# A fused decoder on one core: in the last third, the second stream runs twelve steps behind the first

## Chip, core and metric

The kernel runs on one core of one Trainium2 chip. The metric is the device time of one execution in microseconds (us). The core's engines each work through a list of their own, in order: PE (matrix products, with PEld for its weight loads), DVE (vector operations), ACT (activations), POOL (the general engine) and SP (here it only issues DMAs). They wait for one another through semaphores.

## The reference

A decoder of four layers works on x of 32 sequences x 64 positions x 128 features, in float32, with a context tensor of the same shape. Each sublayer reads a layer norm of x and adds its result to x. The change lies in the last layer's two attentions:

```
b, t, _ = x.shape                                   # _L3_attn_ref, on layernorm(x)
proj = x @ W_in.T + b_in                            # 128 -> 3072: q, k, v of 16 heads of 64
q = _rope(q, sin, cos)
k = _rope(k, sin, cos)
att = jnp.einsum('bhqd,bhkd->bhqk', q, k) * scale   # causal mask, softmax
y = jnp.einsum('bhqk,bhkd->bhqd', att, v)
return y @ W_out.T + b_out
...
energy = jnp.einsum('nqhd,nkhd->nhqk', q, k)        # _L3_xattn_ref: 16 heads of 8, q from x, k and v from the context
```

After them comes an expert layer of 64 experts. What precedes is three layers of attentions, a quantised feed-forward network and two mixtures of experts.

## The kernel before

**Tiling.** The 2048 tokens are 16 tiles of 128 tokens (two sequences each). The last layer's attentions (called d3) take them in four rounds (`GROUPS`) of four tiles. A round has two streams (`HALVES`), s = 0 and 1, of two tiles each, with their own slices of all buffers (`HALF[s]`). Scores are block-diagonal: two sequences of 64 share 128 partitions.

**Order.** Each engine has its own `program_d3`, a generator that yields at the end of each step. `take_turns` draws one step of each stream in turn until all are done, and what it draws becomes the engine's list. Before the change a loop over the four rounds calls `take_turns` with both streams, so that both stand at the same step on every engine, and round g + 1 begins when both streams have ended round g.

**The steps of a stream's round.** Step 0: DVE adds the gathered expert outputs to x and takes statistics (L2122, L1541, L1545); POOL forms the inverse root (L2418, L2420). Step 1: DVE scales to xn (L1551), PE turns it, ACT copies it to xnT. Steps 2 to 12: `heads8(0)` and, four steps behind it, `heads8(1)`, each for eight of the sixteen heads. `heads8` has eight steps: PE projects q (0), k (1) and v (2), each evicted by ACT (L1407, L1425); PE makes the scores (3), which wait for DVE's turned q and k, and DVE masks them and takes maxima (L1929, L1932), POOL subtracts (L2466), ACT takes exp (L1178); PE turns the probabilities (4); product with v (5), scaled by DVE (L2156); turn of the output (6); output projection (7), added by DVE (L1911). Step 13 ends the second `heads8` and begins the cross attention l3x: context keys, evicted masked (L1188); 14: xn and its turn; 15: v and q; 16 to 22: scores, softmax (L1925, L1927, L1178), product; 23: turn of the output; 24: output projection, added to x_all (L2176).

**Rotary positions.** q and k of a half need, beside each row, the row 32 partitions away. SP copies them within the on-chip memory with four DMAs each (`turn_halves`, L2592) to `halves_turned` (q) and `t_ab` (k). DVE multiplies copy and original by the tables (L2139) and adds them (L2141), six operations of 128x1024 for q and k together. The copies of the second half overwrite the same buffers and so wait until DVE has used the first ones. SP works its list in order: per round first half of stream 0, first half of stream 1, second half of stream 0, second half of stream 1, then, once PE has made both streams' context values, the load of the next round's context (`load_ctxT`).

**Beside it.** In the first round POOL also issues the gathers of expert outputs for the later rounds, two a step. PSUM has eight banks that PE takes in turn; to take one again it waits until the last reader is done. In the earlier stages `rounds` already strings the rounds of a stream together and `padded` fills each round to a fixed number of steps (`ROUND_STEPS`); `behind` puts empty steps in front.

Of the kernel before, what the change touches and what calls it, by code (L numbers as in the profile page):

```python
# [31 lines left out]
HALVES = 2  # L32
# [6 lines left out]
GROUPS = TILES // TPG  # L39
# [37 lines left out]
STAGE = {"l1a": "d1", "l1x": "d1", "l1f": "d1", "l3a": "d3", "l3x": "d3"}  # L77
STREAMS, PAIRS = 4, 2
ROUNDS = {"d1": PAIRS, "d2": PAIRS, "d3": GROUPS}
ROUND_STEPS = {"d1": 36, "d2": 8}  # L80
PICK_STEPS = {"m1": 1, "m2": 2}
SIGNALS = {"d1": {"xn": 8, "var": 5, "rstd": 5, "max": 8, "shift": 8, "exp": 8, "rowgroup": 9, "ready": 2},
           "d2": {"xn": 6, "var": 3, "rstd": 3, "max": 0, "shift": 1, "exp": 1, "rowgroup": 0, "ready": 1},
           "d3": {"xn": 4, "var": 2, "rstd": 2, "max": 4, "shift": 4, "exp": 8, "rowgroup": 3, "ready": 4}}
LAG = 0
GROUPED = {"l1a": 0, "l1x": 1, "l1f": 2, "l3x": 0}
SC64 = 64.0 ** -0.5
N_NORMS = 4
SLOT_TILES1, SLOT_TILES2 = TILES + E1 - 1, 2 * TILES + E2 - 1
# [73 lines left out]
def take_turns(*programs):  # L163


    for _ in zip_longest(*programs):
        pass
# [24 lines left out]
def behind(program, steps):  # L192
    yield from pause(steps)
    yield from program
# [61 lines left out]
def build(nc, io, out, stop=99):  # L256
# [4 lines left out]
    with ExitStack() as ctx:  # L261
# [201 lines left out]
        HALF = [half(s) for s in range(STREAMS)]  # L463
# [94 lines left out]
        def _(pe):  # L558
# [525 lines left out]
            def rounds(program, d, s):  # L1084
                for g in range(ROUNDS[d]):
                    yield from padded(program(g, s, HALF[s]), ROUND_STEPS[d])

# [17 lines left out]
            D_.fill(0, "value_bias", ins)  # L1105
            four_streams(program_d2, "d2", "m2")
            experts("m2", SLOT_TILES2, (("up", "act"),))
            for g in range(GROUPS):
                take_turns(*(program_d3(g, s, HALF[s]) for s in range(HALVES)))

            def gate_turn(q):
                def src(j):
# [63 lines left out]
        def _(act):  # L1176
# [51 lines left out]
            own = Own(act, sig("act_done", 0))  # L1228
# [57 lines left out]
            for g in range(GROUPS // A_GROUPS):  # L1286
                own = Own(act, sig("act_done", 0))
# [3 lines left out]
            own = Own(act, sig("act_done", 0))  # L1291
# [13 lines left out]
            own = Own(act, sig("act_done", 0))  # L1305
# [199 lines left out]
            own = Own(act, sig("act_done", 0))  # L1505
# [2 lines left out]
            four_streams(program_d2, "d2", "m2")  # L1508
            experts(own, "m2", SLOT_TILES2)
            wait_load(act, "sorted_blank")  # L1510
            for g in range(GROUPS):
                take_turns(*(program_d3(own, g, s, HALF[s]) for s in range(HALVES)))


            own = Own(act, sig("act_done", 0))
# [4 lines left out]
            for g in range(PASSES):  # L1520
                own = Own(act, sig("act_done", 0))
# [14 lines left out]
        def _(dve):  # L1536
# [74 lines left out]
            own = Own(dve, sig("dve_done", 0))  # L1611
# [194 lines left out]
            for g in range(GROUPS // A_GROUPS):  # L1806
                own = Own(dve, sig("dve_done", 0))
# [4 lines left out]
            own = Own(dve, sig("dve_done", 0))  # L1812
# [12 lines left out]
            own = Own(dve, sig("dve_done", 0))  # L1825
# [25 lines left out]
            own = Own(dve, sig("dve_done", 0))  # L1851
# [6 lines left out]
            own = Own(dve, sig("dve_done", 0))  # L1858
# [446 lines left out]
            own = Own(dve, sig("dve_done", 0))  # L2305
# [5 lines left out]
            D_.done(own, 0, "value_bias", V.tensor_tensor(C["b3o"], C["b3o"], b[:, 0:P], ALU.add))  # L2311
            four_streams(program_d2, "d2", "m2")
            experts(own, "m2", SLOT_TILES2)
            for g in range(GROUPS):
                take_turns(*(program_d3(own, g, s, HALF[s]) for s in range(HALVES)))


            own = Own(dve, sig("dve_done", 0))
# [78 lines left out]
            for g in range(PASSES):  # L2397
                own = Own(dve, sig("dve_done", 0))
# [12 lines left out]
        def _(pool):  # L2411
# [10 lines left out]
            own = Own(pool, sig("pool_done", 0))  # L2422
# [19 lines left out]
            for g in range(GROUPS // A_GROUPS):  # L2442
                own = Own(pool, sig("pool_done", 0))
# [13 lines left out]
            def program_d(own, d, g, s, W):  # L2457
                def norm(n):
                    root(own, g, "%s_%d" % (d, s), n, W)

                def less_max(k, slot, p):

                    MX = stage(d, "max", s)
                    pool.wait_ge(MX.sem, MX.at(g, k))
                    m = W.mx[:, slot, :].rearrange("p (t h) -> p t h", t=2)
                    own.did(G.tensor_tensor(p, p, bc(m.unsqueeze(3), [P, 2, 4, SEQ]), ALU.subtract), stage(d, "shift", s))  # L2466

                def softmax_heads(name):
                    for n in range(4):
                        less_max(STEP0[name] + n, n % 2, W.soft[:, n % 2, :].rearrange("p (t h k) -> p t h k", t=2, h=4))  # L2470
                        yield


                if d == "d1":
                    norm(0)
                    yield from pause(9)
                    norm(1)
                    yield from pause(3)
                    yield from softmax_heads("l1x")
                    yield from pause(4)  # L2480
                    norm(2)
                    yield
                    norm(3)
                    yield from pause(4)
                    yield from softmax_heads("l1f")
                    yield from pause(4)
                    norm(4)
                    return
                if d == "d2":
                    norm(0)  # L2490
                    yield from pause(4)
                    norm(1)
                    yield from pause(2)
                    norm(2)
                    return

                norm(0)
                yield from pause(2)

                def heads8(hh):  # L2500
                    t = ("l3a", s, hh)
                    yield
                    yield
                    yield
                    for odd in range(2):
                        less_max(2 * hh + odd, odd, step3(W, odd))
                    yield from pause(4)

                yield from in_step(heads8(0), heads8(1), 4)
                norm(1)  # L2510
# [18 lines left out]
            def gather(name, groups, tiles, pace):  # L2529

                if groups[0] == 0:
                    for k in range(tiles - RING, tiles):
                        wait_load(pool, ("slot_y", k % RING), slot_y_load(name, k))
                rows = [rows_of(slot) for slot in slots_of[name]]
                n = 0
                for g in groups:
                    for t in range(TPG * g, TPG * g + TPG):
                        for row, y in zip(rows, (y_first, y_second) if name == "m2" else (y_l1,)):
                            G.indirect_dma_start(y[:, t, :], None, y_dram[0:P * tiles, :], row[t]).then_inc(gathered(t // TPG), 16)
                            n += 1  # L2540
                            if n % pace == 0:
                                yield
# [10 lines left out]
            own = Own(pool, sig("pool_done", 0))  # L2553
# [11 lines left out]
                own.did(G.memset(vbd3[64 * e:64 * e + 64, :, :, 1 - e, :], 0.0), sig("d_vbd3_zero", 1) if e else None)  # L2565
            own.sync()
            take_turns(gather("m2", [0], SLOT_TILES2, 1))
            for g in range(GROUPS):
                streams = [program_d(own, "d3", g, s, HALF[s]) for s in range(HALVES)]
                take_turns(*streams, *([gather("m2", [1, 2, 3], SLOT_TILES2, 2)] if g == 0 else []))  # L2570
            own = Own(pool, sig("pool_done", 0))
            for q in range(GROUPS):
                r = slice(TPG * q, TPG * q + TPG)
# [16 lines left out]
        def _(sp):  # L2590
# [112 lines left out]
                        dma(W.turned[k][r:r + 32, :, :], W.qk3[r ^ 32:(r ^ 32) + 32, k, :, :], ("turned", s, k), 4)  # L2703

            for g in range(GROUPS):
                for hh in range(2):
                    for s in range(HALVES):
                        turn_halves(g, hh, s)
                if g + 1 < GROUPS:
                    for s in range(HALVES):  # L2710
                        D_.take(sp, g, (("l3x", s), "v"))
                    load_ctxT("ctxT_d", g + 1)
# [165 lines left out]
```

How the kernel before makes its waits and increments, by code:

```python
    def sync(self):  # L147
        self.eng.wait_ge(*self.last)
# [91 lines left out]
    def wait_read(self, eng, g, key):  # L240
        reader, k = self.read_no[g, key]
        eng.wait_ge(self.read[reader][self.stream(key)].sem, k)
# [1 line left out]
    def take(self, eng, g, key):  # L244
        eng.wait_ge(self.filled.sem, self.fill_no[g, key])
        return self.bank(g, key)
# [258 lines left out]
        def wait_load(eng, name, g=0, n=1):  # L506
            eng.wait_ge(loaded(name, n).sem, loaded(name, n).at(g, 16 * n - 1))
# [4 lines left out]
        def wait_gathered(eng, name, q):  # L512
            eng.wait_ge(gathered(q), 16 * TPG * {"m1": 1, "m2": 3, "m3": 4}[name])
# [16 lines left out]
        def all_scattered(eng, name, part):  # L531
            rows = {"m1": 0, "m2": TILES}[name] + PICKS[name] * PART_TILES[part].stop
            eng.wait_ge(scattered(), 16 * rows)
# [22 lines left out]
        @block.tensor  # L557
# [26 lines left out]
                def src(j):  # L584
                    pe.wait_ge(xn_sig.sem, xn_sig.at(g, W.T * n + j))
                    if key[0][0] in ("l1m", "l2m"):
                        return xn_keep[:, first_tile(g, key[0][1]) + j, :]
                    return W.xn[:, j, :]
# [14 lines left out]
            wait_load(pe, "consts")  # L603
            wait_load(pe, "wa")
            b = S_.claim(pe, 0, "ct", "dve")
            S_.fill(0, "ct", mm(b[:, 0:TILES], C["tri_bd"], C["fside"]))
            for i in range(2):
                pe.wait_ge(sig("setup_diag", 2).sem, i + 1)
                full(S_, 0, ("ct_rows", i), C["blockones"], t_a[:, i, :], "dve")
                full(S_, 0, ("mask_rows", i), C["blockones"], t_b[:, i, :], "dve")
```

## Time and profile before

| what | value |
|---|---|
| median of 3 runs | 1557.19 us (1553.96 to 1559.49) |
| the profiled execution's own time | 1563.3 us |
| its span, first to last instruction | 1561.5 us |
| mean granted TensorE clock | 0.77 |
| PE / DVE / ACT / POOL busy | 1065.9 / 898.3 / 615.4 / 345.7 us |

The span is of one execution taken with the profiler. Busy time is the sum of an engine's instructions; an engine can be idle because it waits or because its list is done. "Idle before" in a row is the time that the engine stood still in front of the instruction, with what released it. In the stretches, PEclk is the share of full speed that TensorE was granted.

### The profile page before, as it was taken

The numbers are of one execution on the slowest core, as the hardware profiler recorded it, in microseconds if no ns is written. First come the engines' busy times: TensorE is split into PE (matmuls) and PEld (weight loads), VectorE is DVE, ScalarE is ACT, GpSimd is POOL, SyncE is SP. The second block draws the span as 40 slices with busy tenths as digits, with TensorE's granted clock in tenths as the row PEclk, the third lists the DMA queues.
The fourth block names the chain that finished last, engine by engine and source line by source line (L and its number), as shares of the span: only waits on it lengthen the run. The fifth ranks groups of instructions, "written<-read, shape, count | busy, mean of one in ns | idle before, by whom it ended". The sixth has DMA issues, their size and how long they took to land.

```text
span 1561.5 us, 26321 instructions
## 1 busy us (share of the span) xinstructions
PE 1065.9 (68%) x10047; PEld 873.2 (56%) x10047; DVE 898.3 (58%) x2272; ACT 615.4 (39%) x1323; POOL 345.7 (22%) x447
## 2 busy tenths in 40 slices
PE   4635633894888949577576387478778689687652
PEld 2624512863667726477465377366566577575551
DVE  6595777576756666423685211177677576776711
ACT  1533633371634607132221155254545445355120
POOL 2021012041422414201415400432011010111223
PEclk7556565896969959689666599678988789788576
DMA  8000100000000000165100388241120220222053
GB/s 280 14 14 1 27 7 8 2 15 1 1 1 12 19 1 2 57 221 194 32 7 28 114 268 255 80 117 25 40 70 8 55 55 8 55 56 109 11 145 88
DMA packets 84714, 97.63 MB, mean 63 GB/s; under 512 B 19752, under 2 KB 71664, under 8 KB 84336
## 3 DMA queue, kind: packets, MB, share of 16 engines
q1 hardware_dynamic: 80496, 87.56, 19.1%
q0 software_dynamic: 4096, 8.40, 1.8%
q8 instruction: 82, 1.34, 0.4%
q14 instruction: 40, 0.33, 0.1%
HBM read 63.82 MB, written 15.34 MB: 51 GB/s over the span
## 4 chain that ended last, share of the span: by engine, by line
PE 45%; DVE 29%; ACT 7%; DMA 7%; POOL 5%; issue 5%; SPq 1%; DVEq 0%; POOLq 0%; ACTq 0%
PE psum L562 37%; PE psum L566 9%; DMA region_a<-e_dram 4%; DVE region_b L2141 2%; DVE region_b L2139 2%; DVE stats L1541 2%; POOL sorted_dram L2524 1%; ACT L1178 1%; DVE t_ab L2139 1%; DVE region_b L1541 1%; DVE soft L1929 1%; DVE halves_turned L2139 1%; POOL sorted_dram L2582 1%; DVE mx L1932 1%; ACT mT L1188 1%
## 5 line engine op out<-in xcount | busy, mean ns | idle before, releaser
L2466 POOL TENSOR_TENSOR soft<-soft,mx 128x512 f32<-128x512 f32 x64 | 66.7, 1042 | 291.8 <-DVE mx L1932 291.8
L1178 ACT ACTIVATE soft<-soft 128x512 f32<-128x512 f32 (+1 forms) x110 | 67.0, 616 | 132.9 <-POOL soft L2466 111.6
L566 PE MATMUL psum<-consts,xn 128*128 128x128 f32 x88 | 25.8, 403 | 130.8 <-DVE xn L1551 130.7
L562 PE MATMUL psum<-region_b,region_a 128*128 128x128 f32 (+1 forms) x696 | 93.6, 294 | 19.1 <-DMA region_a<-e_dram 18.0
L2418 POOL TENSOR_TENSOR veps<-mv,eps 128x2 f32<-128x2 f32 (+1 forms) x60 | 12.5, 208 | 424.6 <-DVE mv L1545 424.4
L562 PE MATMUL psum<-xnT,wd 128*128 128x256 f32 x312 | 102.3, 483 | 0.0
L1182 ACT ACTIVATE probsT<-psum 128x512 f32<-128x512 f32 (+1 forms) x134 | 71.2, 561 | 73.2 <-PE psum L566 72.6
L562 PEld LDWEIGHTS psum<-region_b,region_a 128*128 128x128 f32 (+1 forms) x696 | 84.6, 204 | 27.2 <-DMA region_a<-e_dram 22.9
L562 PE MATMUL psum<-region_b 64*64 64x64 f32 (+4 forms) x1312 | 64.4, 272 | 50.0 <-DVE region_b L2141 49.5
L566 PEld LDWEIGHTS psum<-consts,xn 128*128 128x128 f32 x88 | 15.0, 171 | 141.0 <-issue 132.1
L566 PE MATMUL psum<-consts,soft 128*128 128x128 f32 (+1 forms) x432 | 71.6, 296 | 31.4 <-DVE soft L1746 14.7
L566 PE MATMUL psum<-consts,region_a 128*128 128x128 f32 x240 | 52.0, 341 | 58.0 <-DVE region_a L1831 24.5
L562 PEld LDWEIGHTS psum<-region_b 64*64 64x64 f32 (+3 forms) x1312 | 54.8, 171 | 57.6 <-issue 55.7
L1182 ACT ACTIVATE xnT<-psum 128x256 f32<-128x256 f32 (+2 forms) x41 | 16.8, 422 | 173.9 <-PE psum L566 173.5
L562 PEld LDWEIGHTS psum<-xnT,wd 128*128 128x128 f32 x312 | 72.5, 246 | 13.7 <-issue 0.7
L2281 DVE COPY region_b<-psum 128x128 f32<-128x128 f32 x58 | 16.9, 292 | 109.2 <-PE psum L562 86.4
L566 PEld LDWEIGHTS psum<-consts,soft 128*128 128x128 f32 (+1 forms) x432 | 49.8, 148 | 48.0 <-issue 30.5
L566 PEld LDWEIGHTS psum<-consts,region_a 128*128 128x128 f32 x240 | 31.9, 162 | 72.4 <-DVE region_a L1831 25.7
L562 PE MATMUL psum<-wd,xnT 128*64 128x256 f32 (+5 forms) x464 | 60.3, 358 | 9.0 <-DVE xnT L1997 9.0
L566 PE MATMUL psum<-consts,region_b 128*128 128x128 f32 (+1 forms) x138 | 36.6, 344 | 42.0 <-DMA region_b<-sorted_dram 34.3
L562 PE MATMUL psum<-mT,t_ab 128*64 128x256 f32 (+1 forms) x576 | 62.6, 358 | 3.0 <-ACT mT L1188 1.5
L562 PE MATMUL psum<-region_b,probsT 128*64 128x128 f32 (+2 forms) x768 | 60.7, 282 | 3.7 <-ACT probsT L1182 3.7
(442 smaller groups left out, 2812.2 us busy)
## 6 DMA issues: line engine op xcount, KB each, us to landing
region_a<-e_dram SPq DMA_DIRECT2D x39, 514.0 KB, 4.7
region_a<-e_dram SPq DMA_DIRECT2D x19, 768.0 KB, 5.2
halves_turned<-region_b SPq DMA_DIRECT2D x64, 128.0 KB, 2.3
t_ab<-region_b SPq DMA_DIRECT2D x64, 128.0 KB, 2.3
region_b<-e_dram SPq DMA_DIRECT2D x1, 4096.0 KB, 13.2
y_sorted_dram<-region_b SPq DMA_DIRECT2D x58, 64.0 KB, 4.5
wd<-wd_dram SPq DMA_DIRECT2D x1, 3430.0 KB, 21.7
region_b<-sorted_dram SPq DMA_DIRECT2D x13, 256.0 KB, 3.2
```

The source lines that it names most:

```text
L562: return nc.tensor.matmul(o, l, r, start=start, stop=stop)
L566: return nc.tensor.transpose(o, i, ident[0:n, 0:n])
L1178: own.did(nc.scalar.activation(o, i, f, **k), sig_)
L1182: B.done(own, g, key, nc.scalar.activation(o, view(b) if view else b, f, **k))
L1188: ins = nc.scalar.activation(W.mT[:, r, :], b[:, 0:N2], ACT.Identity, scale=C["headmask"][:, r:r + 1], **({"bias": bias[:, r:r + 1]} if bi ...
L1541: own.did(V.bn_stats(W.stats[:, j, :], src[:, j, :]))
L1929: D_.done(own, g, key, V.tensor_tensor(p, b, mask, ALU.add))
L1932: own.did(V.tensor_reduce(m, p, AX, ALU.max), stage(d, "max", s))
L2139: own.did(V.tensor_tensor(view, view, bc(C[name].unsqueeze(1).unsqueeze(1), [P, 4, B2, SEQ]), ALU.mult))
L2141: own.did(V.tensor_tensor(W.qk3[:, k, :, :], W.qk3[:, k, :, :], W.turned[k], ALU.add), QK)
L2281: R_.done(own, 0, (name, "y", k), V.tensor_copy(slot_y[k % RING], b[:, 0:P]))
L2466: own.did(G.tensor_tensor(p, p, bc(m.unsqueeze(3), [P, 2, 4, SEQ]), ALU.subtract), stage(d, "shift", s))
```

## The change

A round of d3 is now filled to 28 steps, and each stream's four rounds are strung together. Stream 1 has 12 empty steps in front. On PE, ACT, DVE and POOL one `take_turns` goes over both streams through all rounds, so step n of stream 1 stands in the list beside step n + 12 of stream 0, and the last 12 steps of a round of stream 1 lie beside the next round of stream 0. POOL's gathers are drawn in the same `take_turns`, two a step from the first step on, as before. SP issues the copies of both halves of stream 0 first, then those of stream 1.

```diff
-ROUND_STEPS = {"d1": 36, "d2": 8}
+ROUND_STEPS = {"d1": 36, "d2": 8, "d3": 28}
...
-LAG = 0
+LAG, LAG3 = 0, 12
...
-            for g in range(GROUPS):
-                take_turns(*(program_d3(g, s, HALF[s]) for s in range(HALVES)))
+            take_turns(*(behind(rounds(program_d3, "d3", s), LAG3 * s) for s in range(HALVES)))
...
-            for g in range(GROUPS):
-                streams = [program_d(own, "d3", g, s, HALF[s]) for s in range(HALVES)]
-                take_turns(*streams, *([gather("m2", [1, 2, 3], SLOT_TILES2, 2)] if g == 0 else []))
+            take_turns(*(behind(rounds("d3", s), LAG3 * s) for s in range(HALVES)), gather("m2", [1, 2, 3], SLOT_TILES2, 2))
...
             for g in range(GROUPS):
-                for hh in range(2):
-                    for s in range(HALVES):
+                for s in range(HALVES):
+                    for hh in range(2):
                         turn_halves(g, hh, s)
```

ACT's and DVE's loops are changed as PE's is.

## Rows read from the trace of the kernel before

**Rows 1.** The page, part 1: busy time, share, instructions of each engine.

```profile
PE 1065.9 (68%) x10047; PEld 873.2 (56%) x10047; DVE 898.3 (58%) x2272; ACT 615.4 (39%) x1323; POOL 345.7 (22%) x447
```

**Rows 2.** Stretches: length, PE, PEld, DVE, ACT, POOL busy (instructions), PEclk, DMA, GB/s.

```profile
1001.25:1110.60 109.35, 88.23 (x924) 71.46 (x924) 74.84 (x125) 55.81 (x111) 35.43 (x40) 0.82 0.22 57
...
1220.90:1329.90 109.00, 86.88 (x924) 70.62 (x924) 75.16 (x127) 54.30 (x110) 11.91 (x16) 0.84 0.18 42
1001.25:1439.50 438.25, 350.69 (x3696) 284.08 (x3696) 301.01 (x504) 219.53 (x441) 71.17 (x88) 0.84 0.21 55
```

**Rows 3.** PE in order of time, third round: start, us, operation [idle before].

```profile
1225.45 0.66 PE L566 MATMUL psum<-consts,xn 128*128 128x128 f32 x2 [5.09 <-DVE xn L1551]
...
1244.35 3.03 PE L562 MATMUL psum<-region_b 64*64 64x64 f32 x64 [4.56 <-DVE region_b L2141]
1251.41 3.32 PE L562 MATMUL psum<-region_b 64*64 64x64 f32 x64 [4.03 <-DVE region_b L2141]
...
1259.19 1.89 PE L562 MATMUL psum<-xnT,wd 128*128 128x256 f32 x8
...
1277.35 2.13 PE L562 MATMUL psum<-region_b 64*64 64x64 f32 x64 [2.29 <-DVE region_b L2141]
...
1291.92 1.06 PE L566 MATMUL psum<-consts,soft 128*128 128x128 f32 x8 [1.19 <-ACT soft L1178]
...
1298.48 2.02 PE L562 MATMUL psum<-wd,region_c 128*128 128x128 f32 x16
...
1317.43 1.08 PE L562 MATMUL psum<-mT,qT 128*64 128x256 f32 x8
```

**Rows 4.** DVE in order of time, third round.

```profile
1220.91 0.61 DVE L2122 SCALAR_TENSOR_TENSOR xg<-region_a,mlw,x_all 128x128 f32<-128x128 f32 x2
...
1222.97 0.58 DVE L2122 SCALAR_TENSOR_TENSOR xg<-region_a,mlw,x_all 128x128 f32<-128x128 f32 x2
...
1237.06 1.23 DVE L2139 TENSOR_TENSOR halves_turned<-halves_turned,consts 128x1024 f32<-128x1024 f32 x1 [9.76 <-DMA halves_turned<-region_b]
...
1244.12 1.22 DVE L2139 TENSOR_TENSOR halves_turned<-halves_turned,consts 128x1024 f32<-128x1024 f32 x1
...
1251.18 0.68 DVE L1929 TENSOR_TENSOR soft<-psum,consts 128x512 f32<-128x512 f32 x1
...
1253.82 0.68 DVE L1929 TENSOR_TENSOR soft<-psum,consts 128x512 f32<-128x512 f32 x1
...
1294.13 1.50 DVE L2156 TENSOR_TENSOR region_c<-psum,rs 128x512 f32<-128x512 f32 x2 [0.33 <-PE psum L562]
```

**Rows 5.** Two stretches of 4 us of the third round, columns as in rows 2.

```profile
1247.00:1251.00 4.00, 0.38 (x8) 0.19 (x4) 3.97 (x4) 0.00 (x0) 0.00 (x0) 0.50 0.00 0
...
1259.00:1263.00 4.00, 4.00 (x26) 3.62 (x25) 0.96 (x3) 4.00 (x11) 0.00 (x0) 1.00 0.39 90
```

**Rows 6.** ACT in order of time, third round.

```profile
1255.06 0.63 ACT L1178 ACTIVATE soft<-soft 128x512 f32<-128x512 f32 x1 [0.69 <-POOL soft L2466]
...
1260.74 1.60 ACT L1407 ACTIVATE region_b<-psum,vecs 128x256 f32<-128x256 f32 x4
...
1297.25 2.07 ACT L1182 ACTIVATE region_c<-psum 128x512 f32<-128x512 f32 x4 [3.53 <-PE psum L566]
1300.98 1.93 ACT L1188 ACTIVATE mT<-psum,bm,consts 128x256 f32<-128x256 f32 x4 [1.66 <-PE psum L562]
```

**Rows 7.** POOL in order of time, third round.

```profile
1225.43 0.69 POOL L2420 TENSOR_TENSOR rstd<-veps,neghalf 128x2 f32<-128x2 f32 x1
...
1253.98 1.04 POOL L2466 TENSOR_TENSOR soft<-soft,mx 128x512 f32<-128x512 f32 x1 [0.28 <-DVE mx L1932]
```

**Rows 8.** The chain that ended last, in order of time: one copy, second round.

```profile
1124.98 0.85 ACT region_b L1407 x2
...
1127.81 2.32 DMA t_ab<-region_b
1130.16 1.22 DVE t_ab L2139
```

More of the change, by code:

```diff
@@ L1510, in _ @@
             wait_load(act, "sorted_blank")
-            for g in range(GROUPS):
-                take_turns(*(program_d3(own, g, s, HALF[s]) for s in range(HALVES)))
+            take_turns(*(behind(rounds(program_d3, "d3", s), LAG3 * s) for s in range(HALVES)))
             own = Own(act, sig("act_done", 0))
@@ L2313, in _ @@
             experts(own, "m2", SLOT_TILES2)
-            for g in range(GROUPS):
-                take_turns(*(program_d3(own, g, s, HALF[s]) for s in range(HALVES)))
+            take_turns(*(behind(rounds(program_d3, "d3", s), LAG3 * s) for s in range(HALVES)))
             own = Own(dve, sig("dve_done", 0))
@@ L2567, in _ @@
             take_turns(gather("m2", [0], SLOT_TILES2, 1))
-            for g in range(GROUPS):
-                streams = [program_d(own, "d3", g, s, HALF[s]) for s in range(HALVES)]
-                take_turns(*streams, *([gather("m2", [1, 2, 3], SLOT_TILES2, 2)] if g == 0 else []))
+            take_turns(*(behind(rounds("d3", s), LAG3 * s) for s in range(HALVES)), gather("m2", [1, 2, 3], SLOT_TILES2, 2))
             own = Own(pool, sig("pool_done", 0))
```

## The prediction

> **What bounds the kernel now.** I read the page's totals first, then the last third alone (the table of stretches), then PE and DVE in order of time through its third round, with the waits at the ends of their lines. Over the whole run PE is busy 68% and DVE 58% [rows 1]. The four rounds of the last third take 438.25 us together, 109.0 in the third [rows 2]. In that round PE is busy 86.9 us, DVE 75.2, ACT 54.3, POOL 11.9: no engine is full, PE stands still for 22 us. The reader should see where: 5.1 us at the round's start, until xn comes from DVE; 4.6 and 4.0 us before the scores of the first eight heads; 2.3 us, then a shorter one, before those of the second eight [rows 3]. In front of each of these scores DVE turns q and k: six operations, 7.06 us a stream and half (1237.06 to 1244.12), after 9.8 us without work that end with the copied half [rows 4]. So what ends last is alternately DVE's four blocks of 7.06 us and PE. After such gaps the granted clock is at the lower level (0.50, 1.2 GHz), and once PE has had unbroken work at the upper one (1.00) [rows 5]; 64 score products take 3.0 to 3.3 us at the lower level and 2.1 at the upper [rows 3].
>
> **What the change moves.** No product, vector operation or copied byte is added or removed. Call the streams A (first) and B (second). Today both stand at the same step. Afterwards B's step n is in every engine's program beside A's n+12, and after A's 27 (24 to 27 are nearly empty) A's next round begins beside B's 16. Each engine works its list in the order written, so I follow one stream's first part, from its xn to the turn of its second eight heads' output (steps 0 to 12, about), since only one stream at a time is in it. The stage is then: A's first part alone, four legs X (B's first part beside A's cross attention), three legs Y (the tail of B's steps 12 to 15, then A's next first part beside B's cross attention), and B's cross attention alone.
>
> **The prices.** Products of 8 weights with 256 columns 1.9 us, scores 2.1 (3.0 slow), a turn of 8 tiles 1.06, output product 2.0, a score step of cross attention 1.08 [rows 3]. DVE: start of a round 2.06 a stream (two pairs of accumulations at 0.65, so 0.8 for the statistics; with an output addition in front some 1.3, an estimate), q/k turning 7.06, two masks with maxima 2.64, output scaling 1.5 [rows 4]. ACT: four evictions of q or k 1.6, four masked ones 1.93, four 512-wide ones 2.07, an exp 0.63 [rows 6]. POOL 1.04 for a subtraction, 0.69 for a root, 1.0 with its epsilon and the two handovers [rows 7]. A copy: from the end of the eviction (1124.98 + 0.85 = 1125.83) to DVE's start at 1130.16 it is 4.3 us: four issues, then 2.3 of landing [rows 8].
>
> **One first part undisturbed.** Start 2.1 and rstd 1.0; xn, its turn and eviction 1.3, so q's products start at 4.4 and end at 6.3; eviction to 7.0, copy to 11.3; q and k turned by 18.4 (k's copy is there in time); scores 18.5 to 20.6; masks to 22.2, the last subtraction 23.4, exp 24.0; turn, beside which the second half's projections run, k's to 27.0; values' product to 28.9; scaling 29.6; turning of the second half at once to 36.7; scores to 38.9; masks 40.6; exp 42.4; turn 43.5; values' product 45.4. So 45.5 us.
>
> **Leg X**, from the start of A's last output turn. (1) DVE's list has A's output addition and statistics ahead of B's xn: turn and evictions 1.8, product 2.0, addition and statistics 1.3, so B's xn is at 5.2 instead of 3.1, and A's turn goes ahead of B's q: products 7.2 to 9.1, copy there at 14.3. (2) ACT evicts A's grouped q (2.0) ahead of B's k: k is evicted at 13.8, its copy there at 18.2; turned at 21.75, scores at 21.9. PE has had nothing since 15.8: the gap is 6.1, so the scores run slow (3.0, to 24.9). (3) A's turn and score step, the slow rate, and A's exp, for which ACT waits ahead of B's q: B's probabilities are evicted at 32.6 (undisturbed: turned at 25.1). (4) A's next turn, scores and values (2.2) and B's k and values: products done at 36.9, scaling 37.7, turning to 44.75, scores 44.9, PE idle 2.8. (5) Masks 48.7, exp 50.5, A's output and B's two products: 55.0. X is 55, 9.5 over the undisturbed part.
>
> **Leg Y.** First B's output turn, product, addition, statistics, rstd, xn', values and bias in a row: the same 5.15, then 3.9, together 9.0. Nothing of A is beside it, for A's steps 24 to 27 hold only its output; A's start stands behind B's bias in DVE's list though DVE is free from 5.2 to 6.1. Then A's first part, with B's softmax steps ahead of it: 1.4 on DVE and 1.0 on PE before q, 2.1 while ACT waits for B's exp before k; scores at 30.2 after 5.1 idle; second scores at 50.5; end at 59. Three more gaps (2.5, 3.3, 3.5) with little work between make slow projections likely; [rows 5] has both levels within one round, and I add 1: Y is 60.
>
> **Ends.** A alone at the start: 45.5, with slow projections and first scores (about 1.9 + 1.9 + 1) 50. B's cross attention alone at the end, from its output turn: 9.0 to the bias, four score steps one behind the other on DVE at 1.4 to 16.4, last turn, values, output 5.5: 22 with everything at the upper clock.
>
> **The sum.** 50 + 4 x 55 + 3 x 60 + 22 = 472 us, against 438.25: 34 us more. The profiled execution took 1563.3 us (span 1561.5), 6.1 above the median 1557.2: 1597 by its scale, 1591 by the median's. The rounds give 4 x 115 - 438 = 22 of it, and entering and leaving the staggered order (50 + 22 - 60) 12.
>
> **What costs nothing, and under which cover.** SP's new order: A's second-half copies are issued ahead of B's first-half ones, needed 20 us apart; the context load of the next round now stands behind B's step 15, 7.6 us into Y, and ahead of A's copies, ready at 17: 9 us of cover; without it the whole of A's chain would wait. POOL's 24 gathers go on beside A's first 12 steps; they make its 35.4 us of the first round out of 11.9 [rows 2], about 1 us each, so the eight between the two halves' subtractions take under 10 us where 20 pass; if that failed it would cost at most those 10, once. Load of the last experts' weights: issued about as late before the end as now. PSUM banks: eight; a bank that waits for the other stream's reader behind a turning costs up to 7.06 us; from below, a lag can also free banks early. I take nothing, and keep one such wait a leg in the upper bound only in part (7 in all).
>
> **A rule of the skill.** In the third round PE and DVE are each free for a fifth to a third of the time, and the first part is heavy on DVE where cross attention is heavy on small products [rows 2 to 4]. The Trainium skill ("Perfetto Trace Analysis", Optimization Strategy) says that kernels with several regimes may be improved by interleaving them. By that rule this change gains; it is the first rival.
>
> **The rivals.** (a) Faster, 0.20: the other stream's pieces fall only into gaps. Then X is 45.5 and Y 54.5: 45.5 + 182 + 163.5 + 22 = 413, 25 us less, 1532. For it: PE's 22 us of gaps and DVE's 34 in each round; against: today's gaps are already filled from the other stream, and the added work stands ahead of, not behind, the long chain. With Y 5 over X it wins from X under 50 (72 + 7X + 15 = 438). The middle of this case is about 1543. (b) No change, 0.08: X near 50, half of my disturbances being absorbed by queues, 1557. (c) Much slower, 0.12: PE stays at the lower clock through Y and the end, where it has the sparse stretches: Y 64, X 57, end 25, 495 us in all, 1614. For it: five gaps in Y; against: dense stretches of 10 us lie between. (d) It doesn't do what it says, 0.02: SP holds B's copies back and the streams serialise; that also ends near 1614. (e) Forecast, 0.58: 1575 to 1605, 1591.
>
> **Range and chances.** An error of 2 us a leg is 14 us. 1545 to 1610 leaves out the better half of (a) and most of (c) and (d). A measurement can tell about 0.3% from no change: faster 0.20, same 0.08, slower 0.72. The forecast's own range is 1575 to 1605.
>
> **What would show it.** Right: first parts alternate, 55 and 60 us apart, the two copies of a stream close together; gaps before first-half scores of 5 to 6 us, once per stream and round, eight in all instead of four pairs of 4.6 and 4.0; PE idle about 28 us per round instead of 22, its busy time as before; DVE with about 9 us of little work after each of B's output products; A's start only after B's bias. Wrong: scores one after the other under 50 us apart; or the gaps gone because copies land before DVE's list reaches them. The prediction falls if DVE's turning starts at once after its copy in both streams and PE's own list has been the limit: then only the sum of products counts.

## The result, and the profile after

| | before | after |
|---|---|---|
| median | 1555.58 us (1551.20 to 1559.49, 4 runs) | 1638.25 us (1628.78 to 1644.77, 4 runs) |
| the profiled execution's own time | 1563.3 us | 1628.78 us |
| its span | 1561.5 us | 1627.0 us |
| the four rounds of the last third | 438.25 us | 513.33 us |

The ratio is 1.0527 (1.0466 to 1.0589): slower, on the side that was predicted, but 47 us above the predicted 1591 and outside the range. The profiled executions are only 65.5 us apart, because this one reached the last third early (990.59 us instead of 1001.25; over all kernels of this study, whose code up to there is nearly the same, that start lies between 990.6 and 1005.9). So I compare the stage with itself: +75.1 us.

The page, part 1, and the stretch of the four rounds (columns as in [rows 1] and [rows 2]):

```profile
PE 1092.2 (67%) x10047; PEld 884.6 (54%) x10047; DVE 902.1 (55%) x2272; ACT 614.3 (38%) x1323; POOL 347.4 (21%) x447
...
990.59:1503.92 513.33, 383.89 (x3696) 303.12 (x3696) 305.41 (x504) 219.67 (x441) 72.34 (x88) 0.80 0.18 47
```

Instruction counts are those of [rows 1, 2]: nothing was added. But PE is busy 33.2 us longer for the same 3696 instructions (383.89 against 350.69), at a mean granted clock of 0.80 instead of 0.84. PE's idle time grew by 41.9 (129.4 against 87.6), that is to 32 us a round, where 28 had been forecast for 22. Both halves of the 75.1 us matter. The prediction had only the second: it said "its busy time as before".

PE's waits in the stage: line waited for, us in total, times, longest. Before, the first of these lines (then `DVE region_b L2141`) was 49.5, 16, 5.0:

```profile
PE psum L562 <- DVE region_b L2139: 84.8, 16, 9.0
PE psum L566 <- DVE xn L1549: 42.2, 16, 17.9
```

The wait for the turned q and k, 16 times as before, grew by 35.3 us. The wait for xn stayed (44.3 before; its longest, 17.9 after and 18.6 before, begins ahead of the stage).

With A the first and B the second stream, the starts of their last output turns part the stage into legs: 1043.82, 1104.10, 1169.82, 1230.47, 1295.98, 1353.60, 1419.23, 1479.21. Head 53.2 (forecast 50); X 60.3, 60.7, 57.6, 60.0 (forecast 55); Y 65.7, 65.5, 65.6 (forecast 60); end 24.7 (forecast 22). Each term is above its forecast: 3.2 + 18.5 + 16.9 + 2.7 = 41.3 us over the sum of 472. The staggered pattern is the one forecast; the sizes are not.

PE in order of time, kernel after: the head (A's first part alone, from 990.59), leg X from 1043.82 and the start of leg Y from 1104.10 (columns as in [rows 3]):

```profile
995.59 5.87 PE L562 MATMUL psum<-xnT,wd 128*128 128x256 f32 x16 [0.53 <-ACT xnT L1181]
...
1012.38 3.32 PE L562 MATMUL psum<-region_b 64*64 64x64 f32 x64 [9.04 <-DVE region_b L2139]
1015.63 3.78 PE L562 MATMUL psum<-xnT,wd 128*128 128x256 f32 x8
...
1033.16 3.32 PE L562 MATMUL psum<-region_b 64*64 64x64 f32 x64 [5.93 <-DVE region_b L2139]
1036.41 3.78 PE L562 MATMUL psum<-wd,region_c 128*128 128x128 f32 x16
1039.98 1.51 PE L566 MATMUL psum<-consts,soft 128*128 128x128 f32 x8
...
1043.82 0.63 PE L566 MATMUL psum<-consts,region_c 128*128 128x128 f32 x4
...
1049.76 0.49 PE L566 MATMUL psum<-consts,xn 128*128 128x128 f32 x2 [1.27 <-DVE xn L1549]
...
1051.47 3.44 PE L562 MATMUL psum<-xnT,wd 128*128 128x256 f32 x8
...
1068.11 3.32 PE L562 MATMUL psum<-region_b 64*64 64x64 f32 x64 [6.62 <-DVE region_b L2139]
...
1091.23 2.63 PE L562 MATMUL psum<-region_b 64*64 64x64 f32 x64 [3.02 <-DVE region_b L2139]
...
1093.79 3.78 PE L562 MATMUL psum<-wd,region_c 128*128 128x128 f32 x16
...
1104.10 1.04 PE L566 MATMUL psum<-consts,region_c 128*128 128x128 f32 x8
...
1110.96 0.50 PE L566 MATMUL psum<-consts,xn 128*128 128x128 f32 x2 [2.54 <-DVE xn L1549]
...
1117.48 0.66 PE L566 MATMUL psum<-consts,xn 128*128 128x128 f32 x2 [2.05 <-DVE xn L1549]
...
1119.97 3.40 PE L562 MATMUL psum<-xnT,wd 128*128 128x256 f32 x8
```

The reader should set the second column beside [rows 3]. In both legs q's products take 3.44 and 3.40 where 1.89 stood; in leg X the first scores take 3.32, the second 2.63 instead of 2.13, and the output product after them 3.78 instead of 2.02; the head has 3.78 twice. The gaps of this first leg X are near the forecast: 6.62 before the first scores (forecast 6.1), 3.02 before the second (2.8); over the four legs X they are 6.2 to 7.4 and 3.0 to 4.2. Only the first scores and the step right behind them had been priced as slow; in fact the start of a leg and what follows its second gap run at the lower clock too. The stretches of the same legs (columns as in [rows 2]):

```profile
1062.00:1068.00 6.00, 0.00 (x0) 0.00 (x0) 5.54 (x6) 1.37 (x3) 0.00 (x0) 0.74 0.28 64
1068.00:1074.00 6.00, 5.89 (x76) 4.65 (x76) 3.96 (x6) 1.26 (x2) 2.08 (x2) 0.50 0.01 3
...
1092.00:1098.00 6.00, 6.00 (x71) 5.66 (x69) 3.13 (x5) 1.26 (x2) 2.08 (x2) 0.51 0.01 3
...
1116.00:1122.00 6.00, 4.52 (x15) 2.79 (x16) 3.37 (x7) 1.40 (x3) 0.68 (x1) 0.50 0.00 0
```

PE does nothing at all in 1062 to 1068, the granted clock falls within it (0.74 in the mean), and the next 6 us are full of work at 0.50, the lower level of 1.2 GHz.

DVE in order of time, kernel after, the start of leg Y (columns as in [rows 4]):

```profile
1108.10 0.42 DVE L1909 TENSOR_TENSOR xg<-xg,psum 128x256 f32<-128x256 f32 x1 [3.30 <-PE psum L562]
...
1113.04 0.42 DVE L1915 TENSOR_TENSOR xg<-xg,vecs 128x256 f32<-128x256 f32 x1
1113.49 0.61 DVE L2120 SCALAR_TENSOR_TENSOR xg<-region_a,mlw,x_all 128x128 f32<-128x128 f32 x2
```

B's bias (L1915) ends 9.4 us into the leg, forecast 9.0, and A's next round (L2120) starts only then, 0.03 us later.

### The profile page after: what moved, and what is told of

It is laid out like the page before. It is cut to its first block, busy times and chain, and to the rows that moved or that the text cites. A ratio compares the mean times of both kernels' runs of the same rounds, so it can differ in the third digit from the quotient of the medians.

```text
span 1627.0 us, 26325 instructions
## 1 busy us (share of the span) xinstructions
PE 1092.2 (67%) x10047; PEld 884.6 (54%) x10047; DVE 902.1 (55%) x2272; ACT 614.3 (38%) x1323; POOL 347.4 (21%) x447
## 4 chain that ended last, share of the span: by engine, by line
PE 45%; DVE 28%; ACT 8%; DMA 7%; POOL 5%; issue 5%; SPq 1%; DVEq 0%; POOLq 0%; ACTq 0%
PE psum L562 37%; PE psum L566 8%; DMA region_a<-e_dram 3%; DVE region_b L2139 2%; DVE region_b L2137 2%; DVE stats L1539 2%; SPq L2587 1%; POOL sorted_dram L2521 1%; ACT L1177 1%; DVE t_ab L2137 1%; DVE region_b L1539 1%; POOL sorted_dram L2577 1%; DMA t_ab<-region_b 1%; DVE mv L1543 1%; ACT mT L1187 1%
## 5 line engine op out<-in xcount | busy, mean ns | idle before, releaser
L562 PE MATMUL psum<-region_b 64*64 64x64 f32 (+4 forms) x1312 | 74.2, 304 | 85.3 <-DVE region_b L2139 84.8
L562 PEld LDWEIGHTS psum<-region_b 64*64 64x64 f32 (+3 forms) x1312 | 64.2, 200 | 92.1 <-issue 90.2
L562 PEld LDWEIGHTS psum<-region_b,region_a 128*128 128x128 f32 (+1 forms) x696 | 85.2, 205 | 24.9 <-DMA region_a<-e_dram 20.9
L566 PE MATMUL psum<-consts,soft 128*128 128x128 f32 (+1 forms) x432 | 77.9, 316 | 29.8 <-DVE soft L1744 15.0
L566 PE MATMUL psum<-consts,region_a 128*128 128x128 f32 x240 | 53.3, 346 | 59.2 <-DVE region_a L1829 24.9
L566 PEld LDWEIGHTS psum<-consts,soft 128*128 128x128 f32 (+1 forms) x432 | 55.7, 159 | 46.0 <-issue 25.5
L562 PE MATMUL psum<-mT,t_ab 128*64 128x256 f32 (+1 forms) x576 | 74.3, 396 | 4.8 <-ACT t_ab L1203 3.0
L2279 DVE COPY region_b<-psum 128x128 f32<-128x128 f32 x58 | 16.9, 292 | 109.2 <-PE psum L562 85.6
```

Of the source, the lines that this page charges most:

```text
L562: return nc.tensor.matmul(o, l, r, start=start, stop=stop)
L566: return nc.tensor.transpose(o, i, ident[0:n, 0:n])
L2279: R_.done(own, 0, (name, "y", k), V.tensor_copy(slot_y[k % RING], b[:, 0:P]))
```

## The experiments

Stage and mean length of the legs of each kernel, from its own trace, by the same marks; ratios are of medians, to the kernel before on the same chip. The last two kernels compute something else (experiment 8).

| kernel | ratio (interval) | stage us | X | Y |
|---|---|---|---|---|
| after | 1.0527 (1.0466 to 1.0589) | 513.3 | 59.6 | 65.6 |
| strung_lag0 | 1.0017 (0.9986 to 1.0047) | 435.0 | | |
| chain_first | 1.0520 (1.0470 to 1.0571) | 519.5 | 59.9 | 66.0 |
| fill_after | 1.0312 (1.0255 to 1.0369) | 494.2 | 54.2 | 65.6 |
| fill_all_after | 1.0256 (1.0218 to 1.0295) | 480.6 | 54.8 | 61.1 |
| fill_all_before | 0.9871 (0.9826 to 0.9916) | 419.4 | | |
| steps24 | 1.0405 (1.0355 to 1.0455) | 502.7 | 59.5 | 61.7 |
| lag4 | 1.0224 (1.0183 to 1.0265) | 467.2 | | |
| lag8 | 1.0522 (1.0484 to 1.0559) | 518.5 | | |
| lag4_old_copies | 1.0473 (1.0409 to 1.0538) | 510.2 | | |
| no_copy_after | 1.0427 (1.0368 to 1.0485) | 497.8 | | |
| no_copy_before | 0.9877 (0.9817 to 0.9937) | 417.0 | | |

**1. Is it the stagger at all?** Keep the strung rounds and the filling to 28 steps, take away the lag and SP's new order.

```diff
-LAG, LAG3 = 0, 12
+LAG, LAG3 = 0, 0
...
-                for s in range(HALVES):
-                    for hh in range(2):
+                for hh in range(2):
+                    for s in range(HALVES):
```

> The changed kernel with a lag of 0 instead of 12: rounds strung together and filled to 28 steps, copies in the order of before. Theory (the lag is the whole cost): within 0.3% of the kernel before, about 1557 us, the four rounds near 438 us, since empty steps put nothing into a list. Rival (the filling or the stringing costs): the four rounds over 450 us.

Measured 1559.66 against 1559.05: no difference. Its stretch of the four rounds:

```profile
1000.87:1435.85 434.98, 349.17 (x3696) 284.09 (x3696) 300.65 (x504) 219.35 (x441) 70.47 (x88) 0.85 0.21 55
```

Stringing the rounds and the empty steps at their ends cost nothing here. The loss is all in the lag, with the copy order that goes with it; this run takes both away together.

**2. Is it the order within a step?** The forecast put 9.5 us of leg X on work of A that stands ahead of B's long chain in each list. Here the stream that is in its steps 0 to 12 draws first, on all four engines.

```diff
-            take_turns(*(behind(rounds(program_d3, "d3", s), LAG3 * s) for s in range(HALVES)))
+            first_part_first(lambda s: rounds(program_d3, "d3", s), LAG3, ROUND_STEPS["d3"])
...
+        order = [0, 1]
+        if n >= lag and (n - lag) % total <= 12 and not n % total <= 12:
+            order = [1, 0]
```

> The changed kernel with one difference in the lists of PE, ACT, DVE and POOL: of the two streams the one that stands in steps 0 to 12 of its round is drawn first in each step. It differs from the changed kernel in legs X alone, where the first stream's cross attention stood ahead of the second stream's first part. Theory (what stands ahead in the list is what lengthens the chain): X falls from 59.6 us by 4 to 7, the stage by 16 to 28, about 1615. Rival (the other stream's pieces fill gaps either way): within 5 us of the changed kernel.

Measured 1641.93, the same as the kernel after: the rival expectation. PE in order of time in its leg X from 1056.36:

```profile
1061.16 0.50 PE L589 MATMUL psum<-consts,xn 128*128 128x128 f32 x2 [3.37 <-DVE xn L1572]
...
1061.49 2.77 PE L585 MATMUL psum<-wd,region_c 128*128 128x128 f32 x16
...
1080.33 3.32 PE L585 MATMUL psum<-region_b 64*64 64x64 f32 x64 [6.88 <-DVE region_b L2162]
```

xn is turned 4.8 us into the leg instead of 5.9. But PE stood idle 3.37 us for it, A's output product then took 2.77, and the scores begin 24.0 us into the leg against 24.3. Which stream draws first inside a step is worth nothing here. How much beside-work a step holds at all is another matter, and that this swap leaves.

**3. Is it the clock?** PE gets products whose result nobody reads, in the gap ahead of each pair of score banks, into the very bank that the scores then overwrite; the wait for turned q and k goes behind them. First 16 of them (first half) and 8 (second). A product of 256 columns shows as two instructions in a row, so 16 fillers are x32.

```diff
-                    pe.wait_ge(QK.sem, QK.at(g, 2 * hh + 1))
...
+                        if odd == 0:
+                            for _ in range(FILL[hh]):
+                                mm(b[:, 0:N2], ident, W.xnT)
+                            pe.wait_ge(QK.sem, QK.at(g, 2 * hh + 1))
```

> The changed kernel with idle products ahead of PE's wait for the turned q and k: 16 products of 256 columns before the first eight heads' scores, 8 before the second's, into the bank that the scores then overwrite. They change nothing in the result. Theory (the forecast missed because PE's products after each gap ran at the lower clock, some 3 to 5 us a leg): clock near 1.0 in the stage, the stage 20 to 35 us shorter, about 1610. Rival (the slow products lie beside DVE's and ACT's chain): within 5 us of the changed kernel, or longer by the products' own time where a gap was shorter than they are.

Measured 1610.38, 28 us less than the kernel after; the stage is 19.1 shorter, a little under the 20 expected. All four X fell, to 54.4, 54.4, 54.0, 53.9. No Y did. Two rows of PE, one stretch and one row of DVE in its first leg Y show two things that stand against it:

```profile
1133.69 7.17 PE L563 MATMUL psum<-xnT,consts 128*128 128x256 f32 x32
1140.79 1.91 PE L563 MATMUL psum<-region_b 64*64 64x64 f32 x64
```

```profile
1116.00:1122.00 6.00, 4.14 (x19) 1.79 (x16) 3.32 (x11) 1.58 (x4) 0.89 (x2) 0.50 0.01 3
```

```profile
1137.69 1.22 DVE L2143 TENSOR_TENSOR region_b<-region_b,t_ab 128x1024 f32<-128x1024 f32 x1
```

k is turned at 1137.69 + 1.22 = 1138.91, and PE is busy with the 16 fillers, which began at 1133.69, until 1140.79: 1.9 us given away. And the start of Y, from the gaps at B's and A's xn on, still runs at the lower clock (0.50). Which of the two weighs more wasn't separated. So the numbers of fillers were then cut to the gap of each stream, and five, four, two and one were put ahead of the short waits for xn:

```diff
+FILL = ((8, 5), (14, 6))
+FILL_XN = {(("l3a", 0), 0): 4, (("l3x", 1), 1): 5, (("l3x", 0), 1): 2, (("l3a", 1), 0): 1}
...
+                    if j == 0:
+                        for _ in range(FILL_XN.get((key[0], n), 0)):
+                            mm(B.bank(g, key)[:, 0:N2], ident, consts[:, 0:N2])
```

> The changed kernel with idle products in every long gap of PE: 8 and 14 ahead of the first eight heads' scores (first and second stream), 5 and 6 ahead of the second eight's, 4 ahead of the first stream's turn of xn, 5 ahead of the second stream's turn before its cross attention, 2 and 1 in the shorter ones. The run with 16 and 8 took the legs X from 59.6 to 54.2 us and left the legs Y at 65.6. Theory (in Y too the miss is the clock: its start, with PE waiting 2.5 and 2.1 us between short products, runs at the lower level until 12 us into the leg): Y falls by 4 to 6, to 60 or 61, X stays at 54 to 55, the stage is 470 to 480 us, as the sum of the forecast, and the kernel 1590 to 1600. Rival (Y is long by its lists, not by the clock): Y stays above 64.

Measured 1598.97 (ratio 1.0256). Its stretch of four rounds, with the head alone in front, PE in its leg X from 1167.62, and its wait for the turned q and k:

```profile
993.89:1048.22 54.33, 38.35 (x325) 31.78 (x325) 28.20 (x42) 18.55 (x36) 26.49 (x28) 0.74 0.24 65
993.89:1474.51 480.62, 418.06 (x4048) 333.95 (x4048) 305.32 (x504) 218.20 (x441) 71.06 (x88) 0.92 0.19 50
```

```profile
1175.17 1.90 PE L564 MATMUL psum<-xnT,wd 128*128 128x256 f32 x8
...
1183.58 6.31 PE L564 MATMUL psum<-xnT,consts 128*128 128x256 f32 x28
1190.56 1.91 PE L564 MATMUL psum<-region_b 64*64 64x64 f32 x64 [0.67 <-DVE region_b L2147]
...
1211.71 1.91 PE L564 MATMUL psum<-region_b 64*64 64x64 f32 x64 [0.79 <-DVE region_b L2147]
1213.55 2.05 PE L564 MATMUL psum<-wd,region_c 128*128 128x128 f32 x16
...
1221.36 1.04 PE L568 MATMUL psum<-consts,region_c 128*128 128x128 f32 x8
```

```profile
PE psum L564 <- DVE region_b L2147: 28.9, 15, 6.5
```

The clock rises to 0.92. q's products take 1.90, scores 1.91, the output product 2.05, and the legs are 54.8 and 61.1 on average, where 55 and 60 were forecast. Of the stage's 41.3 us over the forecast, 32.7 are gone (513.3 to 480.6). 180 products more (360 instructions, 352 of them in the stage) made the kernel 39 us faster by the medians. The 32.7 are a lower bound on what the clock took, since 0.92 isn't 1.00 and some fillers overrun. Above all the head still runs at 0.74 and takes 54.3 us (53.2 without fillers).

**4. Does the kernel before have the same loss?** The same edit there, (8, 4) for A and (8, 2) for B, nine ahead of A's xn and one ahead of B's.

> The kernel before with idle products in the same places: 8 ahead of the first eight heads' scores, 4 and 2 ahead of the second eight's, 9 ahead of the turn of xn at the round's start. Theory (the order before loses to the clock too, but less: of its 88 us of products a round about 8 to 9 are the lower clock's): 4 to 7 us a round, 1530 to 1542. Rival (with both streams at one step the slow products lie beside DVE's 14 us blocks): within 5 us of the kernel before.

Measured 1539.93, ratio 0.9871 (0.9826 to 0.9916), as expected: 1.3% faster than the kernel before, with an interval clear of 1. Stretch, then PE in its third round:

```profile
996.32:1415.75 419.43, 374.48 (x3934) 300.72 (x3934) 300.60 (x504) 218.50 (x441) 71.40 (x88) 0.95 0.22 57
```

```profile
1226.25 1.91 PE L564 MATMUL psum<-region_b 64*64 64x64 f32 x64
...
1233.31 1.91 PE L564 MATMUL psum<-region_b 64*64 64x64 f32 x64 [1.50 <-DVE region_b L2149]
```

It gains 18.8 us in the stage, the changed kernel 32.7. With both clocks mended as far as this goes, the staggered order still takes 480.6 - 419.4 = 61.2 us more. So by this comparison at least 13.9 of the 75.1 us are additional clock loss and at most 61.2 are order. The clocks aren't mended alike: the stage is at 0.95 there and at 0.92 here, and the difference lies in the head. With the head at the 45.5 us of its prices, an estimate, some 9 us more go to the clock: about 52 of order and 23 of clock. These two facts answer different questions: my sum missed by 41 mainly because it priced clock loss too low in the changed kernel; the change itself loses mainly by its order.

**5. What do the nearly empty steps cost?** Rounds of 24 steps instead of 28, the lag of 12 kept.

```diff
-ROUND_STEPS = {"d1": 36, "d2": 8, "d3": 28}
+ROUND_STEPS = {"d1": 36, "d2": 8, "d3": 24}
```

> The changed kernel with rounds of 24 steps instead of 28. In the changed kernel a leg X (second stream's first part) takes 59.6 us and a leg Y (first stream's) 65.6, because in Y the second stream's output, norm, values and bias stand ahead of the first stream's start with nothing beside them. Theory: with 24 steps both legs are alike, Y falls to about 60, three of them give 18 us back, and the kernel still is slower than before by about 60 (1620). Rival (the first part's own length is the limit, wherever it begins): no more than 5 us back.

Measured 1623.31. The stretch:

```profile
996.84:1499.56 502.72, 368.22 (x3696) 295.02 (x3696) 305.69 (x504) 218.83 (x441) 70.72 (x88) 0.82 0.18 48
```

X stays (59.5), each Y is 3.9 us shorter (61.7), where I had expected 5.6; the stage gives 10.6 us back and not 18. So much is gained when A's next start no longer stands behind B's bias. It isn't the bulk.

**6. Other lags.** `LAG3` of 4 and of 8, nothing else.

> The changed kernel with a lag of 4 steps. Theory (the loss is that only one stream at a time is in its first part, 12 of 28 steps): with 4, eight of twelve steps overlap, a round costs about a third of the way from 109 to 125 us, 455 to 470 us for the stage, 1575 to 1590. Rival (any stagger costs the same, by the separate waits for each copy): 1625 to 1640.

> The changed kernel with a lag of 8 steps. Theory: four of twelve steps overlap, two thirds of the way, 480 to 495 us for the stage, 1600 to 1615. Rival as for the lag of 4: 1625 to 1640.

```profile
1004.89:1472.12 467.23, 349.38 (x3696) 277.29 (x3696) 308.92 (x504) 221.62 (x441) 70.76 (x88) 0.85 0.20 51
```

```profile
993.31:1511.76 518.45, 386.32 (x3696) 313.56 (x3696) 307.62 (x504) 221.37 (x441) 71.57 (x88) 0.77 0.18 46
```

lag4, the first, came as expected in the stage (455 to 470), 32 us over lag 0; its 1593.65 is 4 above the expected 1575 to 1590. PE's busy time is that of lag 0 and its clock 0.85, so this loss is order and not clock. lag8 was a miss: I expected 480 to 495 in the stage and it took 518.5, with the lowest clock of the stages shown (0.77) and PE busy 386.3 us, so clock loss is in it as well as order. Its two legs are uneven, 49.5 and 78.9 us on average, together 128.4 against 125.2 at 12: with a lag of 8 in 28, A's next round begins 20 steps after B's. A line through the lags was the wrong picture; the two distances, lag and 28 - lag, both count. How the 128.4 comes about piece by piece wasn't followed.

**7. SP's new order.** lag4 with the copies in the old order.

```diff
-                for s in range(HALVES):
-                    for hh in range(2):
+                for hh in range(2):
+                    for s in range(HALVES):
```

> The lag of 4 steps with SP's copies in the order of before (first halves of both streams, then second halves). At a lag of 12 that order can't be built, since SP would wait for the second stream's first half, which PE makes after the first stream's second. Theory (at a lag of 4 SP holds the second stream's first-half copies behind the first stream's second-half ones): 2 to 4 us a round less than with the new order, 1575 to 1588. Rival (copies arrive in time either way): within 5 us of the lag of 4 (1594).

I had the sign wrong: 1636.34, and the stage is 43 us longer than with the new order (510.2 against 467.2). DVE in order of time, then SP's issues (start, us from first to last issue) in one of its rounds:

```profile
1180.27 1.23 DVE L2137 TENSOR_TENSOR halves_turned<-halves_turned,consts 128x1024 f32<-128x1024 f32 x1 [9.20 <-DMA halves_turned<-region_b]
```

```profile
1167.65 2.52 SPq L2587 DMA_DIRECT2D halves_turned<-region_b  x4
...
1173.20 2.69 SPq L2587 DMA_DIRECT2D t_ab<-region_b  x4
...
1176.00 2.52 SPq L2587 DMA_DIRECT2D halves_turned<-region_b  x4
1178.63 2.54 SPq L2587 DMA_DIRECT2D t_ab<-region_b  x4
```

At a lag of 4 DVE's list has A's second half right behind A's first, but SP hands out B's first-half copies ahead of it (1167.65, 1173.20) and A's only at 1176.00. DVE stands 9.2 us without work; in lag4, of the four such operations between 1136 and 1194, only the first has a wait. PE then stands 10.5 us before the scores, and PE's busy time in the stage is 364.1 us at a clock of 0.81 (349.4 at 0.85 in lag4), so some of the 43 us is again the clock. So SP's new order is a part that the stagger needs, at least at this lag; at 12 the old order wasn't tried, for the reason given in the expectation, and at 0 the new one wasn't.

**8. Do the copies carry the loss?** The rotation is left out: DVE multiplies q and k themselves by the second table, no copies are made.

```diff
-                        wait_load(dve, ("turned", s, k), 2 * g + hh, 4)
+                        for i in range(2):
+                            D_.wait_read(dve, g, (t, "p", k, i))
...
-                        dma(W.turned[k][r:r + 32, :, :], W.qk3[r ^ 32:(r ^ 32) + 32, k, :, :], ("turned", s, k), 4)
+                        pass
```

> The changed kernel without SP's copies: DVE multiplies q and k themselves, not a turned copy, by the sine tables, waits for ACT's evictions in place of the copies, and does as many operations of the same size; the rotation is left out of the computation. Theory (the copy ends the wait only in the first halves of the legs X and of the first one; elsewhere DVE comes to it late): 3 to 5 us for each of five legs, 15 to 25 us less, 1613 to 1623, so that 55 to 65 us over the kernel before remain. Rival (asking for the copies one stream at a time is the loss): over 50 us less, to 1585 or lower.

> The kernel before without SP's copies, in the same way, the rotation left out. Theory: one copy wait a round is at the end of DVE's 9.8 us without work, about 5 us a round, 1535 to 1542. So the copies cost both orders about the same and the difference between them stays 75 to 90 us. Rival (they cost the staggered order alone): 1550 to 1557.

```profile
993.20:1490.99 497.79, 378.97 (x3696) 297.43 (x3696) 304.40 (x504) 219.41 (x441) 74.48 (x88) 0.82 0.04 14
```

```profile
1000.52:1417.53 417.01, 345.00 (x3696) 281.64 (x3696) 300.79 (x504) 219.62 (x441) 71.11 (x88) 0.86 0.05 17
```

Measured 1623.92 (expected 1613 to 1623) and 1541.07 (expected 1535 to 1542). The stage gets 15.5 us shorter in the changed order (first stretch) and 21.2 in the old one. The medians of the two stay 1623.92 - 1541.07 = 83 us apart, as with copies. So waiting for the copies is no part of the change's loss.

## Why the prediction was right in part, and where it failed

**The bound and the moved pieces: right.** First parts alternate, X and Y legs can be told apart, A starts only after B's bias, and the gaps have the forecast places. With most of the clock loss taken away, the mean legs came within 1.1 us of 55 and 60 (experiment 3). Part of that closeness is luck, since 55 and 60 had about 1 us of slow rate in them: against 54 and 59 without it, 0.8 and 2.1 are left.

**The step that failed: the size of the slow rate, in legs X and Y** and in the head, that is, for X, "so the scores run slow (3.0, to 24.9)" and "the slow rate" in (3), for Y "little work between make slow projections likely" and "I add 1: Y is 60". The mechanism was in the sum, its size was not. I let the first scores and the step right behind them run slow and went on at the upper clock. In the first X the milestones, forecast then measured from 1043.82, are: first scores 21.9, 24.3; second scores 44.9, 47.4; end 55.0, 60.3. q's products took 1.5 us more than priced, and after the second scores 12.9 us passed instead of 10.1, with the output product at 3.78. In the first Y, from 1104.10: B's bias 9.0, 9.4; A's first scores 30.2, 33.0; second scores 50.5, 55.6; end 60, 65.7. With fillers X is 4.8 shorter and Y 4.5; I had allowed some 1 a leg. Over the stage, fillers give back 32.7 us, where the sum had about 11.5 for the lower clock (4.5 in the head and 1 in each of seven legs) and the head wasn't mended.

**The hint was in the rows.** [rows 3] has second scores at 2.13 after a gap of 2.3 and first ones at 3.03 after 4.6. I judged by those. But the same trace of the kernel before has these rows of PE behind its scores (the gap before the last was 1.59):

```profile
1254.66 3.78 PE L562 MATMUL psum<-xnT,wd 128*128 128x256 f32 x8
...
1279.40 3.41 PE L562 MATMUL psum<-wd,region_c 128*128 128x128 f32 x16
...
1286.65 3.21 PE L562 MATMUL psum<-wd,region_c 128*128 128x128 f32 x16
```

The output product that I priced at 2.0 took 3.41 and 3.21 there, right behind second scores at 2.13 and 2.31: the granted clock was 0.98 from 1276 to 1279 and 0.59 from 1279 to 1283. So after a short gap it was the work behind the scores that ran slow, and the price of the scores alone hid it. The staggered order adds the sparse start of a leg, which stays at 0.50 (1116 to 1122). PE busy time was the line to forecast: "its busy time as before" is where +33 us stood to be found.

**Ends.** Head 53.2 for 50: the same term. At the lower clock were q and k (5.87 for 16 products, 3.8 priced), both scores (3.32 each for 2.1), the eight products behind the first scores (3.78 for 1.9), the output product (3.78 for 2.0) and two turns (0.6 and 0.45 more), together 9.2 us over 45.5's prices, where 4.5 had been allowed. If all of it lay in the chain, 53.2 - 9.2 = 44 agrees with the undisturbed 45.5 to 1.5 us. The fillers of experiment 3 didn't bridge the gaps there (scores still at 3.32, clock 0.74): its head took 54.3. End 24.7 for 22, 23.8 with fillers; the remainder wasn't traced.

**What costs nothing: right for the copies** (experiment 8) and for the strung rounds and gathers (experiment 1; POOL 72.34 us in the stage, before 71.17). That SP's order holds nothing up was right, but I had not seen that the old order would cost 43 us at a short lag. **The empty steps** of leg Y, priced by "together 9.0" and "Nothing of A is beside it", are worth 3.9 a leg when taken away; that most of that row would run in sequence anyway is only argued.

**The order of the lists.** That X is 9.5 over the undisturbed part came out near: 54.8 with fillers is 10.8 over the 44 just worked out. But the reason given for it, A's pieces drawn ahead of B's, isn't borne out: changing who draws first did nothing (experiment 2). That the beside-work in the same steps makes up the 9.5 is only argued; it wasn't taken away alone.

**The rivals.** (a), interleaving two regimes, fell: no lag above zero was better than lag 0 here. The Trainium skill ("Perfetto Trace Analysis", Optimization Strategy) has interleaving as something that may improve such kernels; at lags of 4, 8 and 12 the stage took 467, 518 and 513 us against 435, so the measurement decides against it here. (b), no change, fell. (c), PE at the lower clock through Y and the end, with 495 us and 1614, had the right mechanism and was still 18 us short. It gave X 57, Y 64 and the end 25; they took 59.6, 65.6 and 24.7, so the end was right and X, at which it hardly looked, lost nearly as much over its 55 as Y over its 60. It had 0.12. (d) fell: the streams did not serialise, B's first part runs beside A's cross attention in every leg X.

**Totals.** The stage missed by 41.3 us; the medians missed by 47. The 6 between lies outside the stage or in the spread of executions (1628.78 to 1644.77), and stays open.

## What to carry to other kernels

When a change lengthens or multiplies the waits of the matrix engine, price the work after each gap at the lower clock until a row shows it at the upper one, and forecast the engine's busy time as well as its idle time. Before two streams are staggered on engines that work their lists in order, look at which long chain (here copy, turning, scores) exists once per stream: in step, the two streams' gaps before the scores came in pairs; staggered, they came one by one. That this is what the order costs fits lag4, where PE's busy time and clock stay and the stage is still 32 us longer, but no run takes the chain's length away alone. An issue queue that feeds a list should hold its transfers in that list's order: at a lag of 4 the other order cost 43 us.

## What the runs showed of the hardware that was not expected

- Work that nobody reads can pay. In the old order 128 more products (256 instructions, 238 of them in the stage: 3934 for 3696) brought 1557.83 to 1539.93 us, with the stage's granted clock at 0.95 instead of 0.84; in the changed order 180 more took 39 us off.
- The gap costs more behind it than its own length: the 6.62 us before the first scores were forecast to half a microsecond, and with the work that came at the lower clock PE was busy 33.2 us longer in the stage. After a gap as short as 2.29 us the scores still ran near the upper clock (2.13) and the product behind them did not (3.41 instead of 2.02).
- Filler should end before what it bridges: where it ended 1.9 us after the turned k was ready, and the leg's start was still at 0.50, leg Y gained nothing (65.6), although the stage's mean clock had gone from 0.80 to 0.91; with fewer there, and four ahead of xn, Y was 61.1.
